# Relative attention: band in halves of a head, one ring of query rows, three rotating PSUM pairs, band added by transposes

**Profile.** How to read it: one execution, slowest core, us unless ns; L and a number is a source line. 1 busy time by engine, 2 the same in 40 slices (tenths; PEclk the granted TensorE clock), 3 DMA queues, 4 the chain that set the end, 5 groups by cost and what they waited for, 6 DMA issues and landing times. The chain is left out here.

```text
span 1997.6 us, 24488 instructions
## 1 busy us (share of the span) xinstructions
PE 1500.7 (75%) x7819; PEld 797.2 (40%) x7820; DVE 1231.3 (62%) x2045; ACT 832.7 (42%) x1278; POOL 607.4 (30%) x422
## 2 busy tenths in 40 slices
PE   7636666726666769999754888888888888883994
PEld 6212222402222435555532555545555555553442
DVE  2799999689999645555346555555555555522221
ACT  2644343354434234445351555555555555441110
POOL 1376664068666020000023222222222322203003
PEclk7869999869999889999865999999999999996997
DMA  1112220012221010000045454444445445205001
GB/s 49 37 65 74 73 74 21 13 58 84 74 73 53 0 25 1 1 1 1 5 150 172 132 164 134 152 153 142 133 152 158 139 134 162 90 1 185 19 29 50
DMA packets 147177, 161.62 MB, mean 81 GB/s; under 512 B 14623, under 2 KB 123973, under 8 KB 146976
## 3 DMA queue, kind: packets, MB, share of 16 engines
q1 hardware_dynamic: 145456, 157.03, 25.1%
q0 software_dynamic: 1648, 3.68, 0.7%
HBM read 116.23 MB, written 43.81 MB: 80 GB/s over the span
## 5 line engine op out<-in xcount | busy, mean ns | idle before, releaser
L1568 ACT ACTIVATE l_probT<-ps 128x1024 f32<-128x1024 f32 x256 | 261.9, 1023 | 264.2 <-PE ps L1467 263.8
L391 POOL TENSOR_TENSOR m_flat<-m_du,m_brow 128x1024 f32<-128x1024 f32 x128 | 306.1, 2396 | 133.2 <-DVE m_hs L623 118.5
L463 PE MATMUL ps<-m_work,ident 128*128 128x512 f32 x512 | 256.4, 624 | 113.1 <-DVE m_work L634 113.1
L534 ACT ACTIVATE ps<-m_delta,m_rate 128x512 f32<-128x512 f32 x256 | 176.9, 692 | 266.0 <-DVE m_hs L623 266.0
L1603 DVE TENSOR_REDUCE l_seen<-ps 128x1 f32<-128x128 f32 (+2 forms) x192 | 119.8, 624 | 212.2 <-PE ps L1438 212.2
L1384 POOL TENSOR_TENSOR l_band<-l_band,l_rel 128x1024 f32<-128x1024 f32 x32 | 61.2, 1912 | 470.9 <-DMA l_band<-rel_rows 470.9
L1467 PE MATMUL ps<-ident,l_band 128*128 128x128 f32 x1408 | 203.2, 278 | 0.0
L1467 PEld LDWEIGHTS ps<-ident,l_band 128*128 128x128 f32 x1408 | 195.0, 194 | 18.5 <-issue 2.1
L463 PEld LDWEIGHTS ps<-m_work,ident 128*128 128x128 f32 x512 | 88.5, 192 | 255.9 <-DVE m_work L634 164.4
L1605 DVE TENSOR_REDUCE l_seen<-ps 128x1 f32<-128x768 f32 (+2 forms) x192 | 118.5, 617 | 87.1 <-PE ps L1438 87.1
L1438 PE MATMUL ps<-l_kl,l_qs 75*128 75x512 bf16 (+3 forms) x384 | 110.7, 343 | 78.2 <-DVE l_seen L1609 52.1
(11 more groups left out here) (262 smaller groups left out, 2265.5 us busy)
## 6 DMA issues: line engine op xcount, KB each, us to landing
rel_rows<-l_rel SPq DMA_DIRECT2D x32, 1028.0 KB, 5.9
m_brow<-b_rows SPq DMA_DIRECT2D x64, 512.0 KB, 3.7
l_band<-rel_rows SPq DMA_DIRECT2D x32, 1024.0 KB, 5.7
l_band<-rel_rows SPq DMA_DIRECT2D x32, 512.0 KB, 7.0
qk_parts<-p_part SPq DMA_DIRECT2D x9, 512.0 KB, 2.7
l_qb<-qk_parts SPq DMA_DIRECT2D x96, 48.0 KB
l_qs<-qk_parts SPq DMA_DIRECT2D x96, 48.0 KB
l_kl<-qk_parts SPq DMA_DIRECT2D x96, 48.0 KB
```

The source lines that it names most:

```text
L391: pool.tensor_tensor(drive[:, g % RING, :], du[:, m, b * SEQ:(b + 1) * SEQ], brow[:, i % RING, :], ALU.mult)\
L463: mm = pe.matmul(ps[:, 2 * m + c, :], T["ident"][:, :], prod[:, g % RING, c * CH:(c + 1) * CH], start=False, stop=False, skip_group_check= ...
L534: act.activation(ps[:, DEC + c, :], delta[:, m, chunk(2 * b + c)], ACT.Exp, scale=rate[:, m, n:n + 1])\
L1568: act.activation(probT[:, t % NPB, :].rearrange("p (c t) -> p c t", t=CH), ps[:, bank:bank + 2, :], ACT.Exp)\
```

**Starting point.**

| what | value |
|---|---|
| time, median of 3 (lowest to highest) | 1996.63 us (1989.68 to 2004.4) |
| profiled execution, its own time | 1999.33 us |
| its span | 1997.6 us |
| busy PE, DVE, ACT, POOL over the span | 75%, 62%, 42%, 30% |
| mean granted TensorE clock | 0.914 |
| first relative product of the attention starts | 1034.88 us |
| store of `rel` to DRAM, 1028 KB, issue to landing | 5.9 us (median) |
| load of the band, 1024 KB and 512 KB, issue to landing | 5.7 us and 7.0 us (median) |
| end of the heads (output products of the layer start) | 1784.3 us |

**Computes.**

```python
# x: (2, 1024, 128), 16 heads of 8, w = 128, so 2 * 16 = 32 pairs of batch and head
q, k, v = jnp.split((x @ Wqkv.T + bqkv).reshape(b, s, h, 3 * hd), 3, axis=-1)   # each turned to (b, h, s, hd)
content = jnp.einsum('bhik,bhjk->bhij', q, k) / scale
offsets = jnp.clip(idx[None, :] - idx[:, None], -w, w) + w
rp = jnp.einsum('bhik,rk->bhir', q, Wr) + br                                    # Wr: (257, 8)
pos = jnp.take_along_axis(rp, jnp.broadcast_to(offsets, (b, h, s, s)), axis=-1)
attn = jax.nn.softmax(content + pos, axis=-1)
out = jnp.einsum('bhij,bhjk->bhik', attn, v)
```

**Change tried.** The band is stored, reloaded and trimmed in halves of a head (4 tiles each), the reload is one DMA of 1,536-byte runs where it was two, and waits on the band are by halves. The query rows for the relative products and for the scores share one ring of 6 heads, so each head's rows are read from DRAM once. First and second scores take turns on three PSUM pairs (banks 0 to 5) in the order of their issue, each waiting for the reader of the use three before. The band is added with `is_transpose=True`. The loop is written out for all heads.

```diff
-        qb = sb("qb", [KPOS, 2, SEQ], BF16)
+        NQ = 6
+        HALF = NT_B // 2
+        slots = (NQ, NSL, NSL)
+        stack = [sb(n, [KALL, slots[a], SEQ], BF16) for a, n in enumerate(("qs", "kl", "kr"))]
...
-        LOOPS = NG // 4 - 2
-
         def rel_bank(g, k):
 
-            return 2 + k % 4 if isinstance(g, int) and g < 2 else 7
-
-        def score_bank(g, t):
-
-            return 2 * ((NT_B * g + t) % 3) if isinstance(g, int) and g < 2 else 0
-
-        def stages(eng, body):
-
-            with eng.Fori(0, LOOPS) as i:
-                for q in range(4):
-                    body(4 * i + q, q, lambda k: True, lambda k, n: n * i + k // (4 // n))
-            for u in range(2):
-                for q in range(4):
-                    g = 4 * (LOOPS + u) + q
-                    body(g, q, lambda k: g + k < NG, lambda k, n: n * (LOOPS + u) + k // (4 // n))
+            return 2 + k % 4 if g < 2 else 7
+
+        FIRST, SECOND = 1, 2
+        order = [(FIRST, g, t) for g in range(2) for t in range(NT_B)] + [(SECOND, 0, 0)]
+        for g in range(NG):
+            for t in range(NT_B):
+                if t < NT_B - 1:
+                    order.append((SECOND, g, t + 1))
+                if g + 2 < NG:
+                    order.append((FIRST, g + 2, t))
+            if g + 1 < NG:
+                order.append((SECOND, g + 1, 0))
+        turn_of = {use: i for i, use in enumerate(order)}
+
+        def pair_of(kind, g, t):
+
+            return 2 * (turn_of[kind, g, t] % 3)
+
+        def stages(body):
+
+            for g in range(NG):
+                body(g, g % 4, lambda k: g + k < NG)
...
+            def load_q(g):
+
+                rows = dram["rows"][Q_][:, g * HD:(g + 1) * HD, :]
                 for k in range(NP3):
-                    sp.dma_start(dst[k * NP3 * HD:(k + 1) * NP3 * HD, s, :], rows(a, first, k)).then_inc(sem, 16)
-
-            def load_qb(first, s):
-                load_rows(qb, s, Q_, first, qb_loaded[s])
-
-            def load_stack(first, s):
-                for a in range(3):
-                    load_rows(stack[a], s, a, first, stack_loaded[s])
-
-            def store_rel(g, s2, reads_before):
-                sp.wait_ge(rel_copied, NT_B * g + NT_B + 1)
-                if reads_before is not None:
-                    sp.wait_ge(band_loaded[s2], reads_before)
-                sp.dma_start(dram["rel"][s2].rearrange("t (p r) -> p t r", p=P), rel[:, s2, :, :]).then_inc(rel_stored, 16)
-
-            def load_band(g, s2, s4):
-                sp.wait_ge(rel_stored, 16 * g + 16)
-                flat = dram["rel"][s2]
-                sp.dma_start(band[:, s4, :, 0:2 * P], flat[:, 0:P * 2 * P].rearrange("t (p c) -> p t c", p=P))\
-                  .then_inc(band_loaded[s2], 16)
-                sp.dma_start(band[:, s4, :, 2 * P:3 * P], flat[:, P:P + P * 2 * P].rearrange("t (p c) -> p t c", p=P)[:, :, P:2 * P])\
-                  .then_inc(band_loaded[s2], 16)
-
-            def load_max(g, s4):
+                    sp.dma_start(stack[Q_][k * NP3 * HD:(k + 1) * NP3 * HD, g % NQ, :],
+                                 rows[k:k + 1].broadcast_to([NP3, HD, SEQ])).then_inc(q_loaded[g % 3], 16)
+
+            def load_keys(g):
+                for a in (KL_, KR_):
+                    rows = dram["rows"][a][:, g * HD:(g + 1) * HD, :]
+                    for k in range(NP3):
+                        sp.dma_start(stack[a][k * NP3 * HD:(k + 1) * NP3 * HD, g % NSL, :], rows)\
+                          .then_inc(keys_loaded[g % NSL], 16)
+
+            def store_rel(g, x):
+
+                own = slice(x * HALF, (x + 1) * HALF)
+                sp.wait_ge(rel_copied, NT_B * g + (x + 1) * HALF + 1)
+                if g >= 2:
+                    sp.wait_ge(band_loaded[g % 2][x], 16 * (g // 2))
+                sp.dma_start(dram["rel"][g % 2, own].rearrange("t (p r) -> p t r", p=P), rel[:, g % 2, own, :])\
+                  .then_inc(rel_stored, 16)
+
+            def load_band(g, x, stores):
+
+                own = slice(x * HALF, (x + 1) * HALF)
+                flat = dram["rel"][g % 2, own]
+                skewed = bass.AP(flat.tensor, flat.offset, [[2 * P, P], [P * NREL, HALF], [1, 3 * P]])
+                sp.wait_ge(rel_stored, 16 * stores)
+                if g >= NSL:
+                    sp.wait_ge(s2_ready, NT_B * (g - NSL) + (HALF + 1, NT_B)[x])
+                sp.dma_start(band[:, g % NSL, own, :], skewed).then_inc(band_loaded[g % 2][x], 16)
+
+            def load_max(g):
                 sp.wait_ge(n_copied, g + 1)
-                sp.dma_start(stack[Q_][MAX_ROWS, s4, :], nrow[:, :]).then_inc(n_loaded, 16)
-
+                sp.dma_start(stack[Q_][MAX_ROWS, g % NQ, :], nrow[:, :]).then_inc(n_loaded, 16)
...
+            def body(g, q, live):
+                if live(3):
+                    store_rel(g + 3, 1)
+                    if g:
+                        sp.wait_ge(s2_ready, NT_B * g)
+                    load_keys(g + 3)
+                    load_band(g + 3, 1, 2 * g + 8)
                 if live(5):
-                    first = at(g + 5)
-                    sp.wait_ge(rel_ready, NT_B * (g + 4))
-                    load_qb(first, (q + 1) % 2)
-                if live(3):
-                    first = at(g + 3)
-                    store_rel(g + 3, (q + 1) % 2, 32 * per(q + 3, 2))
-                    sp.wait_ge(s2_ready, NT_B * g + 4 * NT_B)
-                    load_band(g + 3, (q + 1) % 2, (q + 3) % NSL)
-                    load_stack(first, (q + 3) % NSL)
+                    load_q(g + 5)
                 if live(1):
-                    load_max(g + 1, (q + 1) % NSL)
-
-            stages(sp, body)
+                    load_max(g + 1)
+                if live(4):
+                    store_rel(g + 4, 0)
+                    load_band(g + 4, 0, 2 * g + 9)
...
+            def trim(g, x):
+
+                own = slice(x * HALF, (x + 1) * HALF)
+                last, first = band[:, g % NSL, own, 2 * P:3 * P], band[:, g % NSL, own, 0:P]
+                pool.wait_ge(band_loaded[g % 2][x], 16 * (g // 2) + 16)
+                pool.tensor_tensor(last, last, rel[:, g % 2, own, NREL - 1:NREL].broadcast_to([P, HALF, P]), ALU.subtract)\
                     .then_inc(band_step, 1)
                 pool.affine_select(out=first, in_=first, compare_op=ALU.is_ge, fill=0.0, base=0,
-                                   pattern=[[0, NT_B], [1, P]], channel_multiplier=-1).then_inc(band_step, 1)
-                pool.wait_ge(band_step, 2 * g + 1)
-                pool.tensor_tensor(last, last, inside[:, :].unsqueeze(1).broadcast_to([P, NT_B, P]), ALU.mult)\
+                                   pattern=[[0, HALF], [1, P]], channel_multiplier=-1).then_inc(band_step, 1)
+                pool.wait_ge(band_step, 2 * (2 * g + x) + 1)
+                pool.tensor_tensor(last, last, inside[:, :].unsqueeze(1).broadcast_to([P, HALF, P]), ALU.mult)\
                     .then_inc(band_ready, 1)
...
+            def pair_free(kind, g, t):
+
+                if turn_of[kind, g, t] >= 3:
+                    before, g0, t0 = order[turn_of[kind, g, t] - 3]
+                    pe.wait_ge(maxed if before == FIRST else expd, NT_B * g0 + t0 + 1)
...
+                pair_free(FIRST, g, t)
+                bank = pair_of(FIRST, g, t)
...
-                pe.wait_ge(expd, NT_B * g + t + 1)
-                bank = 2 + 2 * (t % 2)
+                pair_free(SECOND, g, t)
+                bank = pair_of(SECOND, g, t)
...
                 for i in range(max(t - 1, 0), min(t + 2, NT_B)):
                     blk = t - i + 1
                     mm = pe.matmul(ps[:, bank + i // 4, (i % 4) * P:(i % 4 + 1) * P], band[:, s4, i, blk * P:(blk + 1) * P],
-                                   ident[:, :], start=False, stop=False, skip_group_check=True)
+                                   ident[:, :], start=False, stop=False, is_transpose=True, skip_group_check=True)
                 mm.then_inc(s2_ready, 1)
...
-                if k == 0:
-                    act.wait_ge(band_ready, g + 1)
+                if k % HALF == 0:
+                    act.wait_ge(band_ready, 2 * g + 1 + k // HALF)
...
-                if t == 0:
-                    dve.wait_ge(band_ready, g + 3)
+                if t % HALF == 0:
+                    dve.wait_ge(band_ready, 2 * g + 5 + t // HALF)
```

More of the change, by code:

```diff
@@ L1244, in relative_attention @@
         fold_set = sem("fold")
-        rows_set, qb_rows_set, lowest_set = sem("rows_set"), sem("qb_rows_set"), sem("lowest")
-        stack_loaded = [sem(f"stack{s}") for s in range(NSL)]
-        qb_loaded, band_loaded = [sem(f"qb{s}") for s in range(2)], [sem(f"band{s}") for s in range(2)]
+        rows_set, q_rows_set, lowest_set = sem("rows_set"), sem("q_rows_set"), sem("lowest")
+        keys_loaded, q_loaded = [sem(f"keys{s}") for s in range(NSL)], [sem(f"q{s}") for s in range(3)]
+        band_loaded = [[sem(f"band{s}{x}") for x in "ab"] for s in range(2)]
```

(146 more changed lines are left out.)

35 lines of the change are left out of this document (7 added, 28 removed).

**Predicted.** TensorE was taken to bound the heads: 21.9 us a head less 3.8 for transposes and 1.3 for rotating pairs gives 16.8, 163 us less over 32 heads. Predicted 1835 us, between 1795 and 1885.

**Outcome.** Run time went down by 7.2%.

The changed kernel takes 1851.51 us (median of 4, 1849.96 to 1853.56); the kernel before 1993.16 us (median of 4, 1988.92 to 2004.4). The ratio is 0.9284, with a 95% interval of 0.926 to 0.9308: 141.7 us less.

What follows compares the result with a forecast made beforehand.

Steps and rivals of the forecast that it cites:

- TensorE bounds the heads: Heads, 1200 to 1300 us: TensorE busy 88.66 of 100 us, DVE 56.07, ACT 51.92; 19.4 of 21.9 us a head.
- The transposes were priced at 3.8 us less a head: Band's 22 blocks a head on TensorE: 6.3 us by products becomes 2.5 us by transposes, 3.8 us less.
- The rotating pairs were priced at 1.3 us less a head: First scores waiting for the single PSUM pair: 1.6 us a head of TensorE's idle time, 1.3 us taken away.
- A head was to take 16.8 us, 5.1 less than 21.9: Head's period: 21.9 - 3.8 - 1.3 = 16.8 us, above DVE's 12.3 and ACT's 11.4; 163 us less over 32 heads.
- Halves and the single load keep the band off the path: Band's round trip: shortened, which keeps it off the path at 16.8 us a head; POOL waits on it, PE does not.
- The way to a slower kernel: SP's band transfers: if halves land no sooner than wholes, 23.2 us a head, about 2038 us; chance of slower 0.03.
- The fewer query loads help DMA: Query row loads: fewer of them help DMA, whose share rises to about 0.6.
- Writing the loop out moves nothing: Loop over heads: written out, it moves nothing, since the last heads, already written out, run at the same rates.

**Why the prediction was right, and where its steps were off.**

The time of 1851.51 us lies in the forecast range of 1795 to 1885 us, 16.5 us above the forecast 1835. **The main cause of the gain is that TensorE bounds the heads, and that two parts of the change take time off it: transposes, which need half the time of the float32 products, and PSUM pairs that rotate, which end TensorE's wait for VectorE's maxima.** With all else as changed (1851.51 us), putting the products back costs 68.3 us, the fixed pairs back 86.1 us, both 131.0 us of the whole 141.7. That the total came so close is in part luck: of the two prices that the forecast added up, 3.8 us a head for the transposes was too high and 1.3 us for the pairs too low, and it had no term for the 12.3 us that the start of the stage gained.

*TensorE bounds the heads.* Right. It is busy 93% of the time after, against 72% for VectorE and 64% for ScalarE, and storing, loading and trimming the band by whole heads again, which makes the store 5.6 us instead of 4.2 and the load 8.1 instead of 5.5, left the time at 1850.57 us.

*The transposes were priced at 3.8 us less a head.* This term was mis-sized: with the pairs rotating they give 2.24 us a head (19.50 to 17.26), 68.3 us in all. The forecast took the cost of a product as busy time over a count, 0.287 us a block, and that of a transpose as the distance between starts, 0.113 us. Like with like, it is 0.223 against 0.110 us between starts (2.5 us a head), or 0.287 against 0.170 us by busy time (42.1 us for 248 blocks; 2.6 us a head). In the timelines the records of three blocks span 0.83 us by products and 0.49 us by transposes, and the next operation starts after 0.67 and 0.33 us: in both cases 0.16 us of the span overlaps what follows. Busy time counts that overlap and the distance between starts does not, and so the mixed pair of measures made the difference half as large again.

*The rotating pairs were priced at 1.3 us less a head,* from one form of the first scores, 1.6 us. This was too low. With products the rotation gives 62.7 us (21.41 to 19.50 us a head), with transposes 86.1 us (19.93 to 17.26). Three things are missing from the forecast's term.

First, the wait is not a fixed sum. With one pair the next first scores wait for the maxima of the last ones, and the band's blocks lie on TensorE beside that chain, not in it; so blocks that end sooner leave more to wait for. With fixed pairs and products, all else as changed, this wait was 16.5 us in 200, with fixed pairs and transposes 28.1. The forecast added the two parts as if each had its own price.

Second, the clock. From 1200 to 1400 us it was granted at 0.98 with fixed pairs and products, 0.97 with fixed pairs and transposes, and 1.00 with rotating pairs in both forms. Heads without a fall take 20.07 us with fixed pairs and transposes, and the mean of ten heads there is 20.51; so by an estimate from these two some 0.4 us a head of the rotation's gain is the clock.

Third, TensorE's busy time a head falls too, also with the clock at 1.00: with products it is 19.17 us in a head with fixed pairs, at a clock of 1.00, and 18.66 us a head with rotating ones. Why was not tested.

The transposes put into the kernel before, alone, gained only 18.7 us. Part of their saving went into the longer wait for VectorE; and 23.9 us more were lost because the rows of maxima were issued behind nine row loads, mainly by five heads of 24.8 to 25.4 us instead of 20 to 21, in which the clock fell to its lower level (0.50) behind that wait.

The account of a head for the step from fixed to rotating pairs, both with transposes (share of idle and busy time of TensorE from 1200 to 1400 us, times the head's period there, 20.51 and 17.63 us): idle 3.24 us became 1.26, busy 17.27 became 16.37, together 2.88 us. The wait of 2.9 us for VectorE is gone; part of it came back as a wait of 1.3 us for ScalarE's copy of the relative products, which had been 0.4 us. That copy of `rel` stands behind an exponential of 1.02 us, as the timeline of the kernel after shows:

```profile
1317.40 1.02 ACT L1588 ACTIVATE l_probT<-ps 128x1024 f32<-128x1024 f32 x1 [0.29 <-PE ps L1490]
...
1318.32 0.38 ACT L1566 ACTIVATE l_rel<-ps 128x257 f32<-128x257 f32 x1
...
1318.75 0.28 PE L1439 MATMUL ps<-wstack,l_qs 75*128 75x257 bf16 x1 [0.85 <-ACT l_rel L1566]
```

*A head was to take 16.8 us, 5.1 less than 21.9.* The 21.9 was right: output copies from 1200 to 1400 us lie 22.0 us apart before. After it is 17.63 us there, 4.4 us less instead of 5.1. The forecast took its 5.1 us 32 times, 163 us. Measured are 31 periods and 130.2 us: 27 of them gain 4.4 us each, and the last four, which have less work beside them, 12.0 us together (20.3, 20.3, 15.3 and 15.1 us became 15.9, 15.6, 13.8 and 13.8).

*Halves and the single load keep the band off the path.* The halves do nothing of the kind: without them the kernel takes 1850.57 us. That TensorE does not wait for the band was enough: a wait for the band's load that only GpSimd feels (134.1 us in 200) costs nothing. The single load was not undone by itself.

*The way to a slower kernel* was two stores and loads a head, one after the other, 23.2 us. It did not come about on two counts. The halves do land sooner than the wholes did, the store in 4.2 us instead of 5.9:

```profile
l_band<-rel_rows SPq DMA_DIRECT2D x64, 768.0 KB, 5.5
rel_rows<-l_rel SPq DMA_DIRECT2D x64, 514.0 KB, 4.2
```

And even so, 4.2 and 5.5 us twice would be 19.4 us, more than the 17.63 us that a head takes. SP waits for a store to land, but not for the load: here a load goes out at 1306.20 us and the next store 2.8 us later, before a load of 5.5 us has landed.

```profile
1301.86 0.36 SPq L1309 DMA_DIRECT2D rel_rows<-l_rel  x1
1306.20 0.37 SPq L1320 DMA_DIRECT2D l_band<-rel_rows  x1
1309.01 0.36 SPq L1309 DMA_DIRECT2D rel_rows<-l_rel  x1
```

*The fewer query loads help DMA.* DMA's share is 0.56 (forecast 0.6), and no wait of TensorE there is for DMA. What the fewer loads alone are worth was not tested. What the runs show is that the order of SP's list matters: in the kernel before, nine row loads stood ahead of the rows of maxima, and with transposes alone, moving the maxima ahead took off 23.9 us. The start of the stage, from the first relative product to the first head's output, is also shorter by 12.3 us, which the forecast did not have; it is short in every kernel that has the changed list of transfers (68.0 to 70.8 us) and long in every one that has the old (81.4 to 82.0 us), with halves or without, and also with the maxima moved ahead. Whether the ring of query rows, the rest of the order or the single load of the band does it was not separated.

*Writing the loop out moves nothing.* Not tested by itself, but in line with the runs: with the transposes and the rotation undone in the changed kernel a head takes 21.41 us, in the kernel before, with its loop, 21.46.

**What to carry to other kernels.**

Price both sides of an exchange in the same measure, and on a busy in-order engine take the distance between starts: busy time over a count includes a part that overlaps the neighbours (0.16 us for three blocks here). Where a stage has two buffers for one use and one for another, the wait on the single one grows as the work between shrinks, so a faster instruction shows its full worth only when the buffers are freed in order of use as well: look at the chain through that buffer before adding up. And a row that a later stage waits for is issued ahead of bulk prefetches in the same queue; such a wait may be invisible until something else gets faster, and it can cost more than its length: compare the granted clock, head by head and over the whole stage, before a wait is priced from one stretch.

**What was not expected of the hardware.**

With fixed pairs TensorE's clock falls in places, for a few us or for some ten. The whole stretch from 1120 to 1620 us was granted 0.98 in the kernel before and 0.94 in it with transposes alone (0.97 with the rows of maxima issued first); with rotating pairs it was 1.00, with transposes and with products. In the changed kernel with fixed pairs and transposes, the windows around one such place (start:end, length, busy us and instructions of PE, its weight loads, DVE, ACT and POOL, granted clock, DMA share, GB/s):

```profile
1300.00:1304.50 4.50, 3.19 (x22) 1.35 (x23) 2.66 (x7) 2.12 (x4) 0.00 (x0) 1.00 0.55 175
1304.50:1308.00 3.50, 3.50 (x15) 0.90 (x14) 2.88 (x7) 0.98 (x2) 2.96 (x4) 0.55 0.44 147
1308.00:1312.00 4.00, 3.41 (x27) 2.72 (x26) 2.28 (x9) 2.99 (x4) 0.09 (x1) 0.97 0.27 65
```

and the timeline of TensorE there:

```profile
1300.67 1.07 PE L1507 MATMUL ps<-l_probT,l_vhead 128*32 128x512 f32 x8
...
1304.33 0.61 PE L1467 MATMUL ps<-l_kl,l_qs 75*128 75x512 bf16 x2 [1.28 <-DVE l_seen L1634]
...
1305.06 1.94 PE L1507 MATMUL ps<-l_probT,l_vhead 128*32 128x512 f32 x8
```

Ahead of 1304.33 us the engine had waited 1.28 us for VectorE. Then the granted clock is 0.55, near the lower of its two levels (1.2 of 2.4 GHz), while the engine is busy all the time, and eight records of products with v take 1.94 us instead of 1.07; by 1308 us it is up again. The same wait passes at other heads without a fall, so it is not shown that this wait alone causes it. With 22 transposes in every head the granted clock is 1.00 from 1200 to 1400 us in the kernel after. The Trainium skill, "TensorE: Matmul & The Clock Gate", Part 4: PE-mode transpose, says that the full clock does not engage for the transpose mode. Among the other products of this kernel, with rotating pairs, no such fall shows. With the transposes put alone into the kernel before, the clock does fall (0.98 to 0.94), but the waits grow at the same time, and the runs do not separate the two.

Tiny VectorE instructions can take as long as the GpSimd ones beside them. In the kernel before a cast of 8 columns, 0.17 us as a rule, took as long as the trim beside it:

```profile
1072.32 2.34 POOL L1389 TENSOR_TENSOR l_band<-l_band,l_inside 128x1024 f32<-128x1024 f32 x1
```

```profile
1072.40 2.28 DVE L1622 CAST l_nparts<-l_nmax 128x8 bf16<-128x8 f32 x1
```

The longest of these casts is 2.281 us before and 1.218 us after, where the trims come in halves and the longest kind of them takes 1.27 us. That agrees with the Trainium skill, "SBUF — State Buffer", section Who interferes with whom, by which VectorE and GpSimd share one pair of ports as a lock held for a whole instruction. With the trims in halves the longest of these casts is half as long, but VectorE is not the bound here, and the time did not move: with the band stored, loaded and trimmed by whole heads again the kernel took 1850.57 us.
